# Transposing gathered embedding rows by DMA as 16-bit halves instead of on TensorE

### Which function is being tuned?

```python
e = jnp.stack([tbl_0[ids[:, 0]], ..., tbl_25[ids[:, 25]]], axis=1)
sd = jnp.einsum('bfd,bd->bf', e, r_dense_features)
ss = jnp.einsum('bfd,bgd->bfg', e, e)
pairs = ss[:, iu, ju]                       # i < j
h = jnp.concatenate([r_dense_features, sd, pairs, r_dense_features], axis=1)
h = jnp.maximum(h @ W_top1 + b_top1, 0.0)   # 607 x 512
h = jnp.maximum(h @ W_top2 + b_top2, 0.0)   # 512 x 256
y = h @ W_top3                              # 256 x 1
```

### Which lines change?

The dense vectors arrive already transposed from a transposed array in HBM, straight into `xT`, and are copied from there into `emb`. Each group of gathered rows is copied by ScalarE into `halved`, with the low and high 16 bits of each float apart ("halve"); a transposing DMA on the SP queue writes `turned`; ScalarE copies that into `emb`, joining the halves again ("move_turn"). There are two buffers of each kind. TensorE keeps the lookups only. The stationary operand of the pair products has 27 columns instead of 32, and the PSUM tile is zeroed once instead of the padding of `emb`.

```diff
+            def turn(pair, q, g):
+                n = NG * q + g
+                sp.wait_ge(halved_ready, 2 * NG * pair + (n + 1))
+                if n >= TURNBUFS or not is_pair(pair, 0):
+                    sp.wait_ge(turn_moved, 2 * NG * pair + (n + 1 - TURNBUFS))
+                slots = [s - 1 for s in GROUPS[g] if s > 0]
+                sp.dma_start_transpose(
+                    turned[n % TURNBUFS][:, 0:HALVES * len(slots), :],
+                    halved[n % TURNBUFS][:, 0:len(slots), :, :].rearrange("b s h d -> b (s h d)")
+                ).then_inc(transposed[n % TURNBUFS], 16)
...
-                        pool.wait_ge(transposed, freed)
+                        pool.wait_ge(halved_ready, freed)
...
+            def halve(pair, q, g, fresh):
+                n = NG * q + g
+                act.wait_ge(gathered[q][g], (16 * GATHERS[g]) * pair + 16 * GATHERS[g])
...
+                nc.scalar.copy(halved[n % TURNBUFS][:, 0:len(slots), :, :],
+                               rows[q][:, slots[0]:slots[-1] + 1, :].bitcast(U16).rearrange("b s (d h) -> b s h d", h=HALVES)
+                               ).then_inc(halved_ready, 1)
...
             def move_turn(pair, q, g, fresh):
-                bank = psT[BANK[q, "turn", g]]
-                act.wait_ge(transposed, 2 * NG * pair + (NG * q + g + 1))
+                n = NG * q + g
                 if not fresh:
                     emb_free(pair, q)
-                slots = GROUPS[g]
-                last = nc.scalar.copy(emb[q][:, :, slots[0]:slots[-1] + 1],
-                                      bank[:, 0:len(slots), :].rearrange("d s b -> d b s"))
                 if g == 0:
...
+                    act.wait_ge(dense_loaded[q], 16 * pair + 16)
+                    nc.scalar.copy(emb[q][:, :, 0], xT[q][:, :])
+                act.wait_ge(transposed[n % TURNBUFS],
+                            (16 * 2 * NG // TURNBUFS) * pair + 16 * (n // TURNBUFS + 1))
+                slots = [s for s in GROUPS[g] if s > 0]
+                nc.scalar.copy(emb[q][:, :, slots[0]:slots[-1] + 1].bitcast(U16),
+                               turned[n % TURNBUFS][:, 0:HALVES * len(slots), :].rearrange("d h b -> d b h")
+                               ).then_inc(turn_moved, 1)
...
             def fill(pair, q, stage, fresh, looks):
                 for kind, g in stage:
                     if kind == "turn":
+                        if g + 1 < NG:
+                            halve(pair, q, g + 1, fresh)
+                        elif q == 0:
+                            halve(pair, 1, 0, fresh)
+                        elif looks:
+                            halve(pair + 1, 0, 0, False)
                         move_turn(pair, q, g, fresh)
...
-            def turn(pair, q, g):
-                pe.wait_ge(gathered[q][g], (16 * GATHERS[g]) * pair + 16 * GATHERS[g])
-                if g == 0:
-                    pe.wait_ge(dense_loaded[q], 16 * pair + 16)
-                for j, s in enumerate(GROUPS[g]):
-                    last = nc.tensor.transpose(psT[BANK[q, "turn", g]][:, j, :], rows[q][:, s, :], ident[:, :])
-                last.then_inc(transposed, 1)
...
-                            psG[c * SLOT:(c + 1) * SLOT, bank, g * NV:(g + 1) * NV],
+                            psG[c * SLOT:c * SLOT + NV, bank, g * NV:(g + 1) * NV],
                             emb[q][:, b, :], emb[q][:, b, 0:NV], start=True, stop=True)
```

More of the change, by code:

```diff
@@ L30 @@
 I32 = mybir.dt.int32
+U16 = mybir.dt.uint16
 ALU = mybir.AluOpType
@@ L70 @@
 GATHERS = [sum(s > 0 for s in slots) for slots in GROUPS]
+HALVES = 2
+TURNBUFS = 2
+assert (2 * NG) % TURNBUFS == 0
 LOOK = [list(range(k, min(k + 2, NP))) for k in range(0, NP, 2)]
@@ L95 @@
 PASSAGE = [(q, kind, g) for q in range(2) for stage in STAGES[q] for kind, g in stage]
-BANK = {x: n % TBANKS for n, x in enumerate(PASSAGE)}
 SPREAD_AT = {(0, "turn", 3): 0, (1, "turn", 0): 2, (1, "look", 2): 3}
@@ L138, in build @@
         idx = [sb(f"idx{q}", [P, NF], I32) for q in range(2)]
-        rows = [sb(f"rows{q}", [P, NR, D]) for q in range(2)]
-        emb = [sb(f"emb{q}", [D, P, SLOT]) for q in range(2)]
+        rows = [sb(f"rows{q}", [P, NR - 1, D]) for q in range(2)]
+        halved = [sb(f"halved{j}", [P, GROUP, HALVES, D], U16) for j in range(TURNBUFS)]
+        turned = [sb(f"turned{j}", [D, GROUP * HALVES, P], U16) for j in range(TURNBUFS)]
+        emb = [sb(f"emb{q}", [D, P, NV]) for q in range(2)]
         xT = [sb(f"xT{q}", [D, P]) for q in range(2)]
@@ L196, in build @@
         looked_up = sem("looked_up")
-        transposed = sem("transposed")
+        halved_ready = sem("halved_ready")
+        transposed = [sem(f"transposed{j}") for j in range(TURNBUFS)]
         turn_moved = sem("turn_moved")
@@ L225, in moved, with previous @@
             return turn_moved, 2 * NG * pair + (NG * q + g + 1)
[L227 to L243, removed]
+        def previous(pair, g):
+            if g >= TBANKS:
+                return look_moved, LOOKS * pair + (LOOKS + g + 1 - TBANKS)
+            last = max(h for h in range(LOOKS) if h % TBANKS == g)
+            return look_moved, LOOKS * pair + (last + 1)
         def before(pair, q):
@@ L253, in load, with load_dense, turns @@
                 if not fresh:
-                    sp.wait_ge(transposed, 2 * NG * pair + (NG * q - NG))
+                    for g in range(NG):
+                        sp.wait_ge(gathered[q][g], (16 * GATHERS[g]) * pair)
                 at = bass.ds((2 * pair + q) * P, P)
                 sp.dma_start(idx[q][:, :], ids[at, :]).then_inc(ids_loaded[q], 16)
-                sp.dma_start(rows[q][:, 0, :], dense[at, :]).then_inc(dense_loaded[q], 16)
+            def load_dense(pair, q, fresh):
+                if not fresh:
+                    sp.wait_ge(l1_done, 2 * pair + (q - 1))
+                    sp.wait_ge(turn_moved, 2 * NG * pair + (NG * q + 1 - 2 * NG))
+                sp.dma_start(xT[q][:, :], dense[:, bass.ds((2 * pair + q) * P, P)]).then_inc(dense_loaded[q], 16)
+            def turn(pair, q, g):
[8 more added lines that the diff above has]
+                ).then_inc(transposed[n % TURNBUFS], 16)
+            def turns(pair, q):
+                for g in range(NG):
+                    turn(pair, q, g)
             sp.dma_start(ids_int[:, :], ids_picked).then_inc(picks_loaded, 16)
             load(0, 0, True)
+            load_dense(0, 0, True)
             for k, f in enumerate(PICKED):
@@ L265, in _ @@
                     load(0, 1, True)
+                    load_dense(0, 1, True)
+                if k == NP - 1:
+                    turn(0, 0, 0)
+                    turn(0, 0, 1)
                 if k >= RAWS:
@@ L279, in _ @@
             sp.dma_start(w3s[:, :], w3).then_inc(consts_loaded, 16)
-            with sp.Fori(1, PAIRS_OF_TILES) as pair:
-                load(pair, 0, False)
-                load(pair, 1, False)
+            for g in range(2, NG):
+                turn(0, 0, g)
+            load(1, 0, False)
+            turns(0, 1)
+            load(1, 1, False)
+            for pair in range(1, PAIRS_OF_TILES - 1):
+                load_dense(pair, 0, False)
+                turns(pair, 0)
+                load(pair + 1, 0, False)
+                load_dense(pair, 1, False)
+                turns(pair, 1)
+                load(pair + 1, 1, False)
+            final = PAIRS_OF_TILES - 1
+            load_dense(final, 0, False)
+            turns(final, 0)
+            load_dense(final, 1, False)
+            turns(final, 1)
         @block.gpsimd
@@ L309, in gather @@
                             pool.indirect_dma_start(
-                                out=rows[q][:, s, :], out_offset=None, in_=tables[f],
+                                out=rows[q][:, s - 1, :], out_offset=None, in_=tables[f],
                                 in_offset=bass.IndirectOffsetOnAxis(ap=idx[q][:, f:f + 1], axis=0),
@@ L327, in move_look @@
             def move_look(pair, g, fresh):
-                bank = psT[BANK[1, "look", g]][:, :, :].rearrange("d (s t) b -> d t s b", t=2)
+                bank = psT[g % TBANKS][:, :, :].rearrange("d (s t) b -> d t s b", t=2)
                 act.wait_ge(looked_up, LOOKS * pair + (g + 1))
@@ L339, in move_look @@
                 nc.scalar.copy(side[:, ks[0]:ks[-1] + 1, :], bank[:, 1, 0:len(ks), :]).then_inc(look_moved, 1)
+            def halve(pair, q, g, fresh):
+                n = NG * q + g
+                act.wait_ge(gathered[q][g], (16 * GATHERS[g]) * pair + 16 * GATHERS[g])
+                if n >= TURNBUFS:
+                    act.wait_ge(transposed[n % TURNBUFS], (16 * 2 * NG // TURNBUFS) * pair + 16 * (n // TURNBUFS))
+                elif not is_pair(pair, 0):
+                    act.wait_ge(transposed[n % TURNBUFS], (16 * 2 * NG // TURNBUFS) * pair)
+                slots = [s - 1 for s in GROUPS[g] if s > 0]
+                nc.scalar.copy(halved[n % TURNBUFS][:, 0:len(slots), :, :],
```

(32 more changed lines are left out.)

### What does the profiler show before the change?

How to read it: one execution, slowest core, us unless ns; L and a number is a source line. 1 busy time by engine, 2 the same in 40 slices (tenths; PEclk the granted TensorE clock), 3 DMA queues, 4 the chain that set the end, 5 groups by cost and what they waited for, 6 DMA issues and landing times.

```text
span 400.4 us, 14833 instructions
## 1 busy us (share of the span) xinstructions
PE 350.5 (88%) x6496; PEld 326.4 (82%) x6496; DVE 225.6 (56%) x150; ACT 115.2 (29%) x305; POOL 281.5 (70%) x298
## 2 busy tenths in 40 slices
PE   1777678999989999899989899899989999899967
PEld 1677577978978898888979799888979799798866
DVE  7966598067750887147950877227960677413330
ACT  3252122141312432132312423133311514033413
POOL 6777777477777777777777777767777777777500
PEclk9988989999999999899999999899999999899989
DMA  4668222122222221212112222222122221121100
GB/s 151 203 226 225 65 53 54 42 53 64 54 52 64 56 53 53 61 48 55 52 52 60 57 54 52 54 55 54 52 52 60 54 59 52 52 60 49 49 3 0
DMA packets 16951, 26.70 MB, mean 67 GB/s; under 512 B 7911, under 2 KB 10923, under 8 KB 16928
## 3 DMA queue, kind: packets, MB, share of 16 engines
q0 software_dynamic: 9216, 18.89, 17.9%
q1 hardware_dynamic: 7680, 7.45, 6.7%
q10 hardware_dynamic: 32, 0.01, 0.0%
HBM read 26.32 MB, written 0.01 MB: 66 GB/s over the span
## 4 chain that ended last, share of the span: by engine, by line
PE 68%; issue 12%; DVE 12%; DMA 3%; POOL 2%; ACT 1%; SPq 1%; POOLq 0%; DVEq 0%
PE psT L574 26%; PE psG L616 13%; PE psH L648 10%; DVE hot L466 9%; PE psT L586 6%; PE psF L661 5%; PE psH L639 3%; POOL rows L309 2%; DMA raw<-tbl 2%; PE psF L669 2%; PE psI L557 2%; DVE gram L489 2%; PE psF L629 1%; DVE low L515 1%; DMA rows<-tbl,idx 1%
## 5 line engine op out<-in xcount | busy, mean ns | idle before, releaser
L309 POOL DMA_INDIRECT rows<-tbl,idx x288 | 280.4, 974 | 95.2 <-issue 84.9
L466 DVE TENSOR_TENSOR hot<-psI,row_f 128x2048 fp32r<-128x2048 f32 (+1 forms) x64 | 152.1, 2420 | 35.6 <-PE psI L557 35.5
L489 DVE STREAM_TRANSPOSE gram<-psG 128x864 f32<-128x864 f32 (+1 forms) x32 | 43.0, 1427 | 119.2 <-PE psG L616 119.2
L574 PE MATMUL psT<-hot,high 128*128 128x256 f32 (+2 forms) x544 | 83.9, 301 | 21.3 <-DVE hot L466 12.7
L574 PEld LDWEIGHTS psT<-hot,high 128*128 128x128 f32 (+2 forms) x544 | 74.5, 204 | 25.3 <-DVE hot L466 12.0
L574 PE MATMUL psT<-hot,low 128*128 128x256 f32 (+2 forms) x544 | 80.1, 294 | 0.0
L574 PEld LDWEIGHTS psT<-hot,low 128*128 128x128 f32 (+2 forms) x544 | 74.6, 203 | 0.0
L616 PE MATMUL psG<-emb 128*32 128x27 f32 x4096 | 55.8, 196 | 9.8 <-issue 6.3
L616 PEld LDWEIGHTS psG<-emb 128*32 128x32 f32 x4096 | 46.3, 109 | 19.8 <-issue 14.5
L337 ACT COPY emb<-psT 128x256 f32<-128x256 f32 x32 | 15.6, 488 | 150.5 <-PE psT L574 150.5
L348 ACT COPY emb<-psT 128x512 f32<-128x512 f32 (+1 forms) x80 | 44.7, 573 | 26.8 <-PE psT L586 26.8
(11 more groups left out here) (37 smaller groups left out, 124.0 us busy)
## 6 DMA issues: line engine op xcount, KB each, us to landing
rows<-tbl,idx POOLq DMA_INDIRECT x288, 2.5
raw<-tbl SPq DMA_DIRECT2D x6, 448.0 KB
raw<-tbl SPq DMA_DIRECT2D x2, 576.0 KB
rows<-dense SPq DMA_DIRECT2D x16, 64.0 KB
w1p<-w_pairs SPq DMA_DIRECT2D x1, 702.0 KB
w1d<-w_dense SPq DMA_DIRECT2D x1, 512.0 KB
w2s<-w SPq DMA_DIRECT2D x1, 512.0 KB
raw<-tbl SPq DMA_DIRECT2D x6, 52.0 KB
```

The costliest lines, as they stand in the source:

```text
L309: pool.indirect_dma_start(out=rows[q][:, s, :], out_offset=None, in_=tables[f], in_offset=bass.IndirectOffsetOnAxis(ap=idx[q][:, f:f + 1], ...
L466: last = nc.vector.tensor_tensor(hot[g % HOTS][:, at:at + ch, :], psI[0:KR, j, :].unsqueeze(1).broadcast_to([KR, ch, 2 * P]), row_f[ch][:, ...
L489: nc.vector.transpose(dst, src).then_inc(gram_turned, 1)
L574: last = nc.tensor.matmul(psT[BANK[1, "look", g]][:, 2 * j:2 * j + 2, :], part[0:kr, c, :], hot[g % HOTS][0:kr, at + c, :], start=(m == 0) ...
```

### What were the times without the change?

| | us |
|---|---|
| median of three runs | 405.52 (403.21 to 406.67) |
| profiled execution | 402.25 |
| its span | 400.4 |
| TensorE busy with matmuls | 350.5 (88%) |
| GpSimd | 281.5 (70%) |
| VectorE | 225.6 (56%) |
| ScalarE | 115.2 (29%) |

### What did the forecast say?

TensorE and GpSimd's gathers were taken as limits side by side. Onto 405.5 us came 28 for seven pairs at 4 each and 5 at the end, less 3 at the first tile: 435; predicted 434 us, between 409 and 475.

### Faster or slower?

Run time went up by 38.1%.

The changed kernel took 558.65 us (median of 5 runs, 557.03 to 567.86) against 405.48 us, a ratio of 1.381 with a 95% interval of 1.373 to 1.389.

The account below looks back on a forecast made before the run.

Parts of the forecast that it names:

- The steps to an even tile: Between an odd tile's products and the next even tile's: five groups need about 14 us, 7 us more per pair of tiles.
- Each copy of four vectors: On ScalarE, two copies of 1024 halfwords per group in place of one, estimated at 1 us each.
- The latency of the transposing DMA: Between the two ScalarE copies of a group: estimated at 4 us per transposing DMA, exposed on the even tiles.
- The steps to an odd tile: Odd tiles hide the copies and DMA under the lookups and give back 3 us each.
- The clock: TensorE's clock over the whole kernel: the sum had no term for a change of it.
- The start: At the first tile: a gain of 3 us, subtracted in the sum.
- The end: After the last gather, transposed as soon as it lands: two copies and a DMA add 5 us.
- The gathers as a limit: GpSimd's stream of 288 gathers takes some 360 us, so work leaving TensorE can gain only some 3 us.
- The strongest way to be not slower: DMA at most 2.5 us, halves well ahead, gathers set the time, near 407 us; chance of within 1%: 0.12.

### Why was the prediction wrong?

The forecast was 434 us, 409 to 475, slower with a chance of 0.84. The direction was right, and the measured 558.65 us lies far above the range: 153 us were lost and 28.5 forecast.

**The main cause** is that ScalarE moves every gathered row twice as 16-bit halves, in its fixed order, with a DMA in between. With the rows copied once as 32-bit words and transposed nowhere, all else as changed, the kernel took 417.5 us, so this route costs 141 of the 153 us. With the DMA alone left out it took 509.3 us (496.1 to 513.0). By the medians the two copies in place of one are 92 us of it (509.3 - 417.5) and the DMA 49 (558.7 - 509.3), by the lowest runs 82 (496.1 - 414.6) and 61 (557.0 - 496.1).

**The steps to an even tile**, from the start of the odd tile's products to the start of the next even tile's, are the step of the forecast that failed most. It put the five groups' way through copy, DMA and copy at 14 us where 7 stood, 7 us more for each pair of tiles; the trace shows 14.7 more (28.2 us against 13.4). The mechanism was the forecast one: five groups pass copy, DMA and copy while TensorE has little to do. What was too small or missing in it:
- Each copy of four vectors (1024 halfwords) was put at 1 us. The one that joins the halves took 1.97 us (1.79 over all groups, some of which have three vectors), five times per tile. The estimate for the other was right: 1.05 us.
- The latency of the transposing DMA was put at 4 us. One in the chain of waits after took 3.05 us (start us, us, what), so this term was not too small. Left out was the queue: the dense load of the tile stands ahead of its transposes in the SP queue and waits for the first layer of the tile before (163 us in all), so a group split at 299.6 us was sent only at 307.9.

```profile
321.57 0.94 ACT halved L388
...
322.53 3.05 DMA turned<-halved
```

- At each of the five returns to the start of TensorE's loop the second layer waited for issue, 6.8 us in the step at 310 us, and ScalarE 3.4 us behind it. With the loop written out the kernel took 541.9 us, 17 less. This was not in the sum.

**The steps to an odd tile** were to give back 3 us each, the transposes being gone. They lost 3.7 us each (36.0 against 32.4). TensorE waits there for ScalarE, up to 1.9 us for the second layer's output before the third layer and 1.7 for the last group's joining copy before the products, and it runs at a lower clock. Only with one copy and no DMA do these steps fall, to 30.6 us.

**The clock** was taken as unchanged. It was 0.97 over the span before and 0.81 in the profiled run after. Stretches of one step to an even tile after (length; busy us and instructions of TensorE, its weight loads, VectorE, ScalarE, GpSimd; granted clock, DMA share, GB/s), and one of the same stage of the kernel before:

```profile
303.00:306.00 3.00, 3.00 (x14) 3.00 (x15) 0.00 (x0) 0.00 (x0) 2.39 (x3) 0.50 0.26 70
303.00:310.00 7.00, 6.47 (x152) 5.92 (x152) 0.00 (x0) 2.42 (x6) 5.25 (x6) 0.76 0.32 82
310.00:314.00 4.00, 0.09 (x8) 0.00 (x0) 3.01 (x3) 1.45 (x2) 3.00 (x4) 0.89 1.26 82
314.00:322.00 8.00, 4.84 (x22) 4.16 (x23) 2.17 (x4) 4.01 (x6) 3.32 (x3) 0.50 0.51 102
```

```profile
175.00:182.00 7.00, 6.30 (x68) 5.41 (x56) 6.26 (x6) 3.48 (x9) 5.48 (x6) 1.00 0.16 45
```

Behind the idle 310 to 314 TensorE runs at 0.50, its 1.2 GHz level. The 0.76 from 303 to 310 holds the same: behind the 1.68 us wait before the products the clock was 0.50 from 303 to 306, and the 24 matmuls of the first layer's pair part took 4.54 us where they took 2.94 before. Over the kernel the matmuls of the first layer's pair part took 61.9 us for the same 372 that took 45.9, and those of the second layer 42.7 against 33.1: TensorE's busy time rose from 350.5 to 368.2 us although 44.3 us of transposes had left it. The kernel with one copy, with the same number of matmuls, had 325.9 us at a clock of 0.93, 42 us less. How much of the 153 us is the clock alone was not measured, as not all of these 42 lie on the path. The Trainium skill (TensorE: Matmul & The Clock Gate, Part 1: The HAM clock gate) has the clock at 1.2 GHz after idle time; the trace agrees, with 0.50 behind the idle stretch.

**The start** was given a gain of 3 us. The first products came 28.2 us later. With the tables and lookups put ahead of the first transposes the kernel took 543.6 us, and 15 of these 28 us were back. In the kernel with one copy and no DMA they came at 41.0 us, 3.4 earlier than before the change, so the rest of the 28 is of the same route.

**The end** was to lose 5 us at the last tile; it lost 8.8 (11.0 - 2.2). With one copy and no DMA the step to the last odd tile took 16.5 us in place of 26.9.

**The gathers as a limit** played no part. The stream that ran almost without a break before (8.8 us of waits for indices) waited 147 us for its index loads, and no copy waited for a gather. That they bound the possible gain was not put to the test either, as no kernel here came below the time before.

**The strongest way to be not slower** (a DMA of at most 2.5 us, halves well ahead, 407 us) fails on the same point: even with no DMA the copies alone keep the kernel at 509 us, 496 in its lowest run. It took the DMA for the doubtful term, where the copies were the large one.

The sum changed its terms one by one, with the rest of the kernel taken as before. In this kernel the chain also put waits between engines behind which the clock fell (0.97 to 0.81 over the span), held back the small copies of the layers, and put index and dense loads in one queue with DMAs that wait. What each of these cost by itself was not measured.

### What carries over to other kernels?

Price a route that frees the busiest engine by what it adds to the in-order engine that feeds it. Here 3 us of transposes per tile on TensorE went for 13.7 us of copies on ScalarE where 2.8 had stood, and a DMA wait, and for half of the tiles TensorE had little other work to hide it. Count elements and not bytes for ScalarE copies: with the same bytes the 16-bit copies took 1.79 and 0.965 us, the 32-bit ones 0.92 and 0.58, means over all groups. And look at what stands ahead of a new DMA in its queue: a load that waits holds up all behind it.

### What did the runs show of the hardware?

- On ScalarE, joining halves with a copy whose output runs at steps took 1.97 us for 128x1024 halfwords; splitting them, with a strided input, took 1.05 us. The 32-bit copies of the same bytes, 128x512, took 1.11 us with an output at steps and 0.62 without.

```profile
L403 ACT COPY emb<-turned 128x1024 uint16<-128x1024 uint16 x48 | 94.6, 1971 | 38.7 <-DMA turned<-halved 38.4
L388 ACT COPY halved<-rows 128x1024 uint16<-128x1024 uint16 x48 | 50.4, 1050 | 0.0
```

- The transposing DMAs between two places in SBUF, of 192 or 256 KB each, moved their bytes in packets of about 250 B, against 1.6 KB in plain DMAs. Their queue took 28.9% of the 16 engines against 14.5% with plain ones, each held the SP queue 1.23 us against 0.47, and in all they cost this kernel 20 us more (two runs of the plain ones). The Trainium skill (Advanced Engine Details and Errata, X-Bar Transpose) calls transposing DMAs of this chip as fast as regular ones; for this shape the share of the engines and the 20 us say otherwise, and the measurement decides.
- TensorE's loop over the pairs was in both kernels. Before, no block of instructions was loaded by the instruction queue q8 between 132 and 360 us, 19 blocks in all; after, blocks were loaded in every pair, 63 in all, and 54 in the kernel with one copy. After the change the returns cost up to 5.0 us of waiting at once; the wait of 4.75 us from 310.1 us had two such blocks loaded from 310 to 312. With the loop written out there were 48 blocks and no such wait. The Trainium skill (Runtime: NRT & Kernel Launch, Instruction fetch mechanics) says that a taken branch whose target is not among the instruction pages at hand waits for a DMA of its page: these waits agree with it. Why the loop before the change, in a kernel with more matmuls (6496 against 6192), was not loaded again is open. The transposing DMAs are not needed for it: without them three of the five returns still waited about 7 us each.
